# Routed experts: half of the gate and up columns computed with the weights stationary

### What does this kernel compute?

```python
def _L1_ffn_ref(x, sg_w, su_w, sd_w, router_w, routing_bias, wg, wu, wd):
    xt = x.reshape(-1, H)
    shared = jax.nn.silu(xt @ sg_w.T) * (xt @ su_w.T) @ sd_w.T
    ...
    topk_p, topk_idx = jax.lax.top_k(probs, TOP_K)
    ...
    g = jnp.einsum('th,eih->tei', xt, wg)
    u = jnp.einsum('th,eih->tei', xt, wu)
    h = jax.nn.silu(g) * u
    y = jnp.einsum('tei,ehi->teh', h, wd)
    routed = jnp.einsum('te,teh->th', w, y)
    return (shared + routed).reshape(orig_shape)
```

### What was edited?

The hidden columns of a block come in four groups of 128 (`NI`). For the first two (`ST`), gate and up take the weights as the stationary operand and the rows as the moving one, so that the result already stands with the hidden columns on the partitions; for the other two the operands stay as before. Down takes the first two groups directly from `hb` and `lb`, and the other two from `hT`; only the latter are transposed and copied. `hb` and `lb` have four buffers in use instead of two, in the room that `hh` and `hl` already had, and ScalarE waits for down before it writes one again.

```diff
+ST = 2
...
             def block_high(k):
                 act.wait_ge(bh_ready, k + 1)
-                act.activation(hb[:, k % 2, :], h[:, k % 2, :], ACT.Copy).then_inc(bhh_ready, 1)
+                if k >= 4:
+                    act.wait_ge(bdn_done, k - 3)
+                act.activation(hb[:, k % 4, :], h[:, k % 2, :], ACT.Copy).then_inc(bhh_ready, 1)
...
-                act.activation(hT[:, k % 2, :], half_bank(1), ACT.Copy).then_inc(ht_ready, 1)
+                act.activation(hT[:, k % 2, 0:2 * (NI - ST) * P], half_bank(1)[:, 0:2 * (NI - ST) * P], ACT.Copy).then_inc(ht_ready, 1)
...
-                ve.tensor_tensor(lb[:, k % 2, :], h[:, k % 2, :], hb[:, k % 2, :], ALU.subtract).then_inc(bhl_ready, 1)
+                ve.tensor_tensor(lb[:, k % 4, :], h[:, k % 2, :], hb[:, k % 4, :], ALU.subtract).then_inc(bhl_ready, 1)
...
-                w = lambda n, q, c: wall[:, bass.ds(at + (q * 3 * NW + n * NW + c * FI), FI)]
+                w = lambda n, q, c, i, m: wall[:, bass.ds(at + (q * 3 * NW + n * NW + c * FI + i * P), m * P)]
                 for n in range(2):
-                    last = product(nc, banks(r, GU[k % 2][n]), [(x(p, c), w(n, q, c)) for c in range(NC) for p, q in ((0, 0), (1, 0), (0, 1))])
+                    for i in range(ST):
+                        product(nc, banks(r, GU[k % 2][n])[:, i * P:(i + 1) * P],
+                                [(w(n, q, c, i, 1), x(p, c)) for c in range(NC) for p, q in ((0, 0), (1, 0), (0, 1))])
+                    last = product(nc, banks(r, GU[k % 2][n])[:, ST * P:FI],
+                                   [(x(p, c), w(n, q, c, ST, NI - ST)) for c in range(NC) for p, q in ((0, 0), (1, 0), (0, 1))])
                 last.then_inc(bgu_done, 1)
...
-                    for i in range(NI):
-                        last = nc.tensor.transpose(half_bank(1)[:, (p * NI + i) * P:(p * NI + i + 1) * P], src[:, k % 2, i * P:(i + 1) * P], ident16[:])
+                    for i in range(ST, NI):
+                        at = p * (NI - ST) + i - ST
+                        last = nc.tensor.transpose(half_bank(1)[:, at * P:(at + 1) * P], src[:, k % 4, i * P:(i + 1) * P], ident16[:])
...
-                x = lambda p, i: hT[:, k % 2, (p * NI + i) * P:(p * NI + i + 1) * P]
+                turned = lambda n: hT[:, k % 2, n * P:(n + 1) * P]
+                x = lambda p, i: (hb, lb)[p][:, k % 4, i * P:(i + 1) * P] if i < ST else turned(p * (NI - ST) + i - ST)
```

### What did one profiled run look like?

How to read it: one execution, slowest core, us unless ns; L and a number is a source line. 1 busy time by engine, 2 the same in 40 slices (tenths; PEclk the granted TensorE clock), 3 DMA queues, 4 the chain that set the end, 5 groups by cost and what they waited for, 6 DMA issues and landing times. The chain is left out here.

```text
span 2170.5 us, 35975 instructions
## 1 busy us (share of the span) xinstructions
PE 1681.3 (77%) x12334; PEld 857.4 (40%) x12350; DVE 1326.1 (61%) x3655; ACT 1112.9 (51%) x1526; POOL 928.5 (43%) x954
## 2 busy tenths in 40 slices
PE   4888888888687895577777765477748888999992
PEld 2222222222254563233333333344325455666661
DVE  2767777775277995356666663445348875555554
ACT  2367776666355895245555543255525553444440
POOL 3135454431358522367777765155324341222220
PEclk9889999999798998679899987699969999999996
DMA  4332233330200000334333300522213332222217
GB/s 100 64 69 49 48 62 60 57 47 2 69 12 1 1 1 11 61 51 64 54 56 55 50 11 11 61 61 55 40 63 117 129 128 72 61 61 61 61 49 244
DMA packets 118707, 126.66 MB, mean 58 GB/s; under 512 B 22020, under 2 KB 105476, under 8 KB 118500
## 3 DMA queue, kind: packets, MB, share of 16 engines
q1 hardware_dynamic: 107828, 101.94, 23.7%
q0 software_dynamic: 6480, 18.23, 2.2%
q10 hardware_dynamic: 4224, 4.19, 0.6%
HBM read 77.94 MB, written 45.16 MB: 57 GB/s over the span
## 5 line engine op out<-in xcount | busy, mean ns | idle before, releaser
L653 ACT ACTIVATE at_pexp<-ps 128x1024 f32<-128x1024 f32 (+3 forms) x480 | 385.8, 826 | 193.2 <-PE ps L890 191.9
L714 DVE TENSOR_REDUCE at_mx<-ps 128x1 f32<-128x512 f32 x512 | 324.4, 684 | 141.2 <-PE ps L897 139.4
L897 PE MATMUL ps<-at_ks,at_qs 48*128 48x512 f16 (+3 forms) x1024 | 290.2, 358 | 89.0 <-DVE at_mx L714 41.4
L161 PE MATMUL ps<-mo_wall,mo_xt 128*128 x1704 | 301.9, 327 | 0.9 <-issue 0.9
L890 PE MATMUL ps<-at_qs,at_ks 50*128 50x512 f16 (+4 forms) x1024 | 249.2, 340 | 28.1 <-DMA at_qs<-at_mhl 23.3
L950 PE MATMUL ps<-at_pexp,at_vaug 128*32 128x512 f32 (+4 forms) x2048 | 222.0, 527 | 15.2 <-issue 11.5
L161 PEld LDWEIGHTS ps<-mo_wall,mo_xt 128*128 128x128 f16 x1704 | 161.1, 98 | 94.9 <-issue 4.2
L2244 POOL DMA_INDIRECT mo_yd<-mo_xn,mo_idu x71 | 68.1, 959 | 271.9 <-DVE mo_xn L2506 266.6
L716 DVE CUSTOM_DVE_ANT_0 at_junk<-ps,at_lmask 128x192 bf16<-128x192 f32 x384 | 115.5, 352 | 79.0 <-PE ps L897 78.1
L897 PEld LDWEIGHTS ps<-at_ks,at_qs 48*128 48x128 f16 x1024 | 75.5, 97 | 204.6 <-DVE at_mx L714 121.9
L2297 ACT ACTIVATE mo_sg<-ps 128x512 f32<-128x512 f32 x71 | 42.4, 597 | 194.5 <-PE ps L161 194.5
(11 more groups left out here) (398 smaller groups left out, 3741.5 us busy)
## 6 DMA issues: line engine op xcount, KB each, us to landing
at_qs<-at_scratch SPq DMA_DIRECT2D x96, 128.0 KB, 7.1
at_ks<-at_scratch SPq DMA_DIRECT2D x96, 128.0 KB, 7.6
mo_xr<-mo_xs SPq DMA_DIRECT2D x71, 136.0 KB, 2.4
at_scratch<-at_qkh SPq DMA_DIRECT2D x64, 128.0 KB, 1.8
at_scratch<-at_qkl SPq DMA_DIRECT2D x64, 128.0 KB, 1.8
x_qs<-x_queries SPq DMA_DIRECT2D x48, 128.0 KB
mo_stage<-in_m_gate SPq DMA_DIRECT2D x9, 512.0 KB, 3.8
mo_stage<-in_m_up SPq DMA_DIRECT2D x9, 512.0 KB, 4.8
```

The costliest lines, as they stand in the source:

```text
L161: last = nc.tensor.matmul(out, lhs, rhs, start=(n == 0), stop=(n == len(terms) - 1))
L653: last = act.activation(columns(pexp[:, U % 2, hh], at, n, stride, width), columns(banks(r, ST[S % 2], 2), at, n, stride, width), ACT.Exp, ...
L714: last = ve.reduce_max(out, score, AX.X)
L897: return nc.tensor.matmul(banks(r, MX[i % 2])[:, piece.at:piece.at + piece.n], qs[rows, (n // 2) % 2, h // 2, piece.idx * P:(piece.idx + 1 ...
```

### How long did it take before?

| what | value |
|---|---|
| time, median of 3 runs | 2176.58 us |
| the profiled execution: its own time, its span | 2172.22 us, 2170.5 us |
| TensorE matmul busy (PE) | 1681.3 us, 77% |
| TensorE weight load busy (PEld) | 857.4 us, 40% |
| VectorE busy (DVE) | 1326.1 us, 61% |
| ScalarE busy (ACT) | 1112.9 us, 51% |
| products of gate, up and down of the blocks (PE, L161, `mo_wall,mo_xt`) | x1704, 301.9 us |
| transposes of the hidden values (PE, L2631) | 2 x 284, 27.4 us each half |
| copy of the turned values (ACT, L2307) | x71, 72.2 us |

### Faster or slower?

The edit cost 2.4% of the run time.

The changed kernel takes 2224.84 us in the median (2221.45 to 2232.89, 8 runs), the kernel before 2175.35 us (2167.26 to 2180.43, 8 runs). The ratio is 1.0237, with a 95% interval of 1.0214 to 1.0259: slower by some 50 us.

The account below looks back on a forecast made before the run. It took TensorE's sequencer to become the limit: 56 x 0.055 + 32 x 0.046 + 0.7 = 5.25 us a block, or 5.5, against 4.57 before, 48 to 66 us more in all. Forecast 2230 us, range 2180 to 2285.

Parts of the forecast that it names:

- The stage is bound by the array before the change, at 4.57 us a block and clock 1.00; the change leaves 4.35 us of columns: Routed stage: TensorE is always busy; if only columns counted, the change would save 0.22 us a block, 16 us in all.
- The limit moves from the array to the sequencer: Routed block after the change: TensorE's sequencer needs 5.25 to 5.5 us to issue, over the array's 4.35 us.
- 32 register operations a block instead of 16: TensorE's sequencer, per block: 16 for the stationary weights, 8 for the moving ones, 8 for down.
- Each register operation costs its 46 ns: TensorE's sequencer: every new address hanging on the expert's register costs 46 ns, so 32 x 0.046 us a block.
- Each product or transpose costs the sequencer 55 to 60 ns: Issue on TensorE's sequencer, read from gate and up: 56 products and transposes a block instead of 36, 56 x 0.055 us.
- The table load and what follows, about 0.7 us: TensorE's sequencer, per block: the 302 ns table load and what follows it add about 0.7 us.
- 5.25 to 5.5 us a block, 48 to 66 us in all: Sequencer time per routed block, against 4.57 us before: 0.7 to 0.9 us more a block over 71 blocks.
- A clock that falls once TensorE has gaps would add to it: TensorE's granted clock, 1.00 before: a fall once the array has gaps would add to the loss; no size given.
- ScalarE's shorter copy is off the path: ScalarE in the routed block: its copy gets shorter, but this was not counted as changing the time.
- The strongest way to the other side, the sequencer issuing faster than read: Register operations were partly held back by a full queue, so the array stays the limit: 2161 us; faster was given 0.13.

### Why the prediction came out near the time, and where its sum was wrong

The forecast was 2230 us, from 2180 to 2285, and the changed kernel took 2224.8 us, against 2175.4 us before.

Point by point:

- *The stage is bound by the array before the change, at 4.57 us a block and clock 1.00; the change leaves 4.35 us of columns.* It held nearly. With all addresses fixed, the changed products and transposes took 4.41 us a block. The gain is 0.16 us and not 0.22, since gate and up in pieces take 2.65 us on the array and not 2.59. It shows only when the sequencer is out of the way, and then it makes the kernel a little faster than before (ratio 0.9925, 0.9902 to 0.9949, with all addresses fixed).
- *The limit moves from the array to the sequencer.* It held. A second table load in each block, which is work for the sequencer alone, made the changed kernel 52 us slower (2276.9 us).
- *32 register operations a block instead of 16.* It held; the trace counts 32.
- *Each register operation costs its 46 ns.* This term was mis-sized. 46 ns is the duration in the row; from the start of one to the start of the next it is 124 ns, with one or two products between them. The kernel before showed this price already. The stretch that the prediction divided up holds eight register operations, and read start by start (1909.380, 1909.500, 1909.795, 1909.919 and on to 1910.416 us) their distances are 120, 295, 124, 125, 124, 124 and 124 ns, whether one or two products lie between; from 1850 to 2100 us none is under 120 ns. The Trainium skill, "Perfetto Trace Analysis", section "Sequencer-only Instruction (DRAIN, etc)", says that the profiler reports only the execution of such an instruction, and that fetch, decode and the semaphore parts are outside. This trace agrees in the direction: 46 ns reported, 95 ns until the product behind it starts.
- *Each product or transpose costs the sequencer 55 to 60 ns.* This term was mis-sized as well, the other way. A second product behind the same register operation starts 15 ns after the first. The number had come from dividing the time that was left after 46 ns an operation by the products, so it carried the missing part of the operations. (Between the first and the last of those eight operations lie 11 products and not 10.5, which changes little.) That the sum came out near is luck as far as these two terms go. The two errors cancel where operations and products grow together: 56 x 0.055 + 32 x 0.046 = 4.55 us as forecast; 32 x 0.124 = 3.97 us measured, plus about 0.6 us that is left for longer gaps and semaphore waits. They do not cancel elsewhere: splitting the products alone, with four transposes more, cost the same 5.33 us a block and not 5.55, and fixing the narrow addresses brought the block to 4.40 us and not 4.6. The kernel before with 16 operations more and no product more would have stayed at 4.57 us by the two prices of the prediction (36 x 0.055 + 32 x 0.046 + 0.7 = 4.15 us for the sequencer); it took 5.26 us in the mean.
- *The table load and what follows, about 0.7 us.* It held: 0.75 us from the load's start to the first register operation of gate (1903.749 to 1904.498 in the trace), and 0.60 us for a second one in the block shown (0.64 in the mean).
- *5.25 to 5.5 us a block, 48 to 66 us in all.* The block is 5.34 us (5.36 in the mean), the loss about 50 us.
- *A clock that falls once TensorE has gaps would add to it.* It did not fall: 1.00 in every stretch from 1850 to 2190 us, with TensorE busy 97% of them, and still 1.00 from 1900 to 2000 us in the kernel with the added register operations, where it was busy 90%.
- *ScalarE's shorter copy is off the path.* It held. In the changed kernel TensorE waits for no other engine from 1850 to 2100 us, and the kernel with its products split that kept the full copy took as long (2222.3 us).
- *The strongest way to the other side, the sequencer issuing faster than read.* It was half true. Products issue far faster than read, register operations far more slowly.

What stays open: why an operation of 46 ns holds back what follows for 95 ns; whether two register operations in a row would share that time; and the longer distances (209, 165 and 164 ns in the block shown), which no run here was made to explain. The 163 distances over 130 ns from 1850 to 2100 us add 9.9 us over 124 ns each, about 0.2 us a block.

### What carries over to other kernels?

Where operands are addressed through a register that is loaded at run time, count the register operations in the loop and not only columns and matmuls: here each piece with an address of its own cost the sequencer one, 124 ns each. Add what else the sequencer does, and compare the sum with the array's work. With the table load (0.75 us) and the rest (0.6 us), 16 operations make an estimated 3.3 us a block, under the array's 4.57; 32 make 5.3 us, over the array's 4.4. Price sequencer work by the distance from one start to the next in a stretch where the queue is not full, never by the duration in the row. When two unknown prices are taken from one measured stretch, their sum may be right for the case at hand and neither price right; a kernel that changes one count without the other tells them apart.

### What did the runs show of the hardware?

- Where the queue ahead of the array is not full, the weight load behind a register operation of 46 ns starts 95 ns after it, and the next register operation 124 ns after it, with one or two products between; the load of the second product follows the first by 15 ns.
- A stream of weight load and product of 128 columns each runs at 56 ns a product at a granted clock of 1.00, while one weight load alone is shown with 98 ns. With 32 register operations a block, gate and up take 3.31 us whether the weights or the rows are stationary in the narrow products.
- A table load into a register of the sequencer takes 0.30 us, and with the operation and the assertion behind it 0.6 to 0.75 us of the sequencer's time. In the kernel before it cost nothing that shows, as TensorE was busy 50.00 of 50.00 us, and with the narrow addresses fixed the block was no longer with the load (4.40 us) than with all addresses fixed and no load (4.41 us). In the changed kernel a second load cost 0.60 us a block.
